# Last feed-forward stage: low parts of the turned activations taken on TensorE and ScalarE, the residual added on GpSimd

## The diff under test

ScalarE copies the high part as before. TensorE then multiplies minus the identity (f32r) by the high part and accumulates onto the turned values in their bank, so that the low part remains there, and ScalarE copies it out; VectorE's two subtractions go. The turns are written as matmuls with `is_transpose` so that the bank can be accumulated on. The down product takes its twelve products with the high part first and waits for the low part only ahead of the last six. The f32 product of the identity with X goes; ScalarE copies the down product to `y_in`, and GpSimd adds X and writes `o`.

```diff
 # ScalarE, order in step s: output, silu, x_T, h_T, magnitude, then new:
+            def x_low_part(t):
+                e.wait_ge(x_left, t + 1)
+                e.activation(flat(xqT[:, t % 2, 1]), xt[:, 0:D], ACT.Copy).then_inc(x_low, 1)
+            def h_low_part(t):
+                e.wait_ge(h_left, t + 1)
+                e.activation(flat(hqT[:, t % 2, 1]), ht[:].rearrange("p a t -> p (a t)")[:, 0:HPAD], ACT.Copy
+                             ).then_inc(h_low, 1)
...
-                e.activation(o[:, t % 2, :], yp[:, 0:D], ACT.Copy).then_inc(o_ready, 1)
+                e.activation(y_in[:, t % 2, :], yp[:, 0:D], ACT.Copy).then_inc(o_ready, 1)
...
                 if has_chain(s):
                     magnitude(s)
+                if is_tile(s - 1):
+                    h_low_part(s - 1)
+                if is_tile(s + 2):
+                    x_low_part(s + 2)
                 if is_tile(s + LEAD + 1):
                     normalise(s + LEAD + 1)
 # VectorE: x_rest and h_rest, between measure(s) and round_off(s), go
-                if is_tile(s + 2):
-                    x_rest(s + 2)
-                if is_tile(s - 1):
-                    h_rest(s - 1)
 # GpSimd, after finish(s)
+            def residual(t):
+                e.wait_ge(o_ready, t + 1)
+                if t >= 2:
+                    e.wait_ge(stored[t % 2], 16 * (t // 2))
+                e.tensor_tensor(o[:, t % 2, :], y_in[:, t % 2, :], X[:, t, :], ALU.add).then_inc(y_ready, 1)
 # TensorE
+            def left_of_x(t):
+                e.wait_ge(x_high, t + 1)
+                e.matmul(xt[:, 0:D], minus[:], flat(xqT[:, t % 2, 0]), start=False, stop=True, skip_group_check=True
+                         ).then_inc(x_left, 1)
+            def left_of_hidden(t):
+                e.wait_ge(h_high, t + 1)
+                e.matmul(ht[:, 0, :], minus[:], flat(hqT[:, t % 2, 0])[:, 0:BLK], start=False, stop=True,
+                         skip_group_check=True)
+                e.matmul(ht[:, 1, 0:HPAD - BLK], minus[:], flat(hqT[:, t % 2, 0])[:, BLK:HPAD], start=False, stop=True,
+                         skip_group_check=True).then_inc(h_left, 1)
...
             def down(t):
-                e.wait_ge(h_low, t + 1)
                 if t >= 1:
                     e.wait_ge(o_ready, t)
-                for c in range(FIC):
-                    n = P if c < FIC - 1 else LAST
-                    for i, (hi, wi) in enumerate(((0, 0), (0, 1), (1, 0))):
-                        e.matmul(yp[:, 0:D], hqT[0:n, t % 2, hi, c, :], wd[0:n, wi, c, :],
-                                 start=(c == 0 and i == 0), stop=False)
-                e.matmul(yp[:, 0:D], ident[:], X[:, t, :], start=False, stop=True).then_inc(yp_ready, 1)
+                for hi, wi in ((0, 0), (0, 1), (1, 0)):
+                    if hi == 1:
+                        e.wait_ge(h_low, t + 1)
+                    for c in range(FIC):
+                        n = P if c < FIC - 1 else LAST
+                        mm = e.matmul(yp[:, 0:D], hqT[0:n, t % 2, hi, c, :], wd[0:n, wi, c, :],
+                                      start=(hi == 0 and wi == 0 and c == 0), stop=(hi == 1 and c == FIC - 1))
+                mm.then_inc(yp_ready, 1)
...
                 if is_tile(s + 1):
                     up_of(s + 1)
                 if is_tile(s - 1):
+                    left_of_hidden(s - 1)
+                if is_tile(s + 2):
+                    left_of_x(s + 2)
+                if is_tile(s - 1):
                     down(s - 1)
```

More of the change, by code:

```diff
@@ L1944, in fp4_feed_forward @@
         xqT, hqT = sb("xqT", [P, 2, 2, KC, P], F32R), sb("hqT", [P, 2, 2, FIC, P], F32R)
-        act, o = sb("act", [P, 2, FI]), sb("o", [P, 2, D])
+        act, o, y_in = sb("act", [P, 2, FI]), sb("o", [P, 2, D]), sb("y_in", [P, 2, D])
+        minus = sb("minus", [P, P], F32R)
         gate, up = pb("gate", [P, 2, BLK]), pb("up", [P, 2, BLK])
@@ L1953, in fp4_feed_forward @@
             "gate_ready", "up_ready", "act_ready", "yp_ready", "o_ready", "padded"))
+        minus_ready, x_left, h_left, y_ready = (sem(s) for s in ("minus_ready", "x_left", "h_left", "y_ready"))
         stored = [sem(f"stored{k}") for k in range(2)]
@@ L2019, in output @@
                 if t >= 2:
-                    e.wait_ge(stored[t % 2], 16 * (t // 2))
-                e.activation(o[:, t % 2, :], yp[:, 0:D], ACT.Copy).then_inc(o_ready, 1)
+                    e.wait_ge(y_ready, t - 1)
+                e.activation(y_in[:, t % 2, :], yp[:, 0:D], ACT.Copy).then_inc(o_ready, 1)
             normalise(0)
@@ L2073, in measure @@
                                 ).then_inc(v_ready, 1)
[L2075 to L2083, removed]
             def round_off(s):
@@ L2130, in finish @@
                                     ).then_inc(hq_ready, 1)
+            def residual(t):
[3 more added lines that the diff above has]
+                e.tensor_tensor(o[:, t % 2, :], y_in[:, t % 2, :], X[:, t, :], ALU.add).then_inc(y_ready, 1)
+            e.wait_ge(padded, 1)
+            e.tensor_scalar(minus[:], ident[:], -1.0, None, ALU.mult).then_inc(minus_ready, 1)
             for s in STEPS:
@@ L2134, in _ @@
                     finish(s)
+                if is_tile(s - 2):
+                    residual(s - 2)
         @block.tensor
@@ L2142, in turn_x @@
                 for c in range(KC):
-                    mm = e.transpose(xt[:, c * P:(c + 1) * P], xq[:, (t - LEAD) % 2, c * P:(c + 1) * P], ident[:])
+                    mm = e.matmul(xt[:, c * P:(c + 1) * P], xq[:, (t - LEAD) % 2, c * P:(c + 1) * P], ident[:],
+                                  start=(c == 0), stop=True, is_transpose=True, skip_group_check=True)
                 mm.then_inc(xt_ready, 1)
+            def left_of_x(t):
[8 more added lines that the diff above has]
+                         skip_group_check=True).then_inc(h_left, 1)
             def product(ps, t, first):
@@ L2172, in turn_hidden @@
                 for c in range(FIC):
-                    mm = e.transpose(ht[:, c // 4, (c % 4) * P:(c % 4 + 1) * P], hq[:, t % 2, c * P:(c + 1) * P],
-                                     ident[:])
+                    mm = e.matmul(ht[:, c // 4, (c % 4) * P:(c % 4 + 1) * P], hq[:, t % 2, c * P:(c + 1) * P], ident[:],
+                                  start=(c % 4 == 0), stop=True, is_transpose=True, skip_group_check=True)
                 mm.then_inc(ht_ready, 1)
             def down(t):
-                e.wait_ge(h_low, t + 1)
                 if t >= 1:
                     e.wait_ge(o_ready, t)
-                for c in range(FIC):
-                    n = P if c < FIC - 1 else LAST
-                    for i, (hi, wi) in enumerate(((0, 0), (0, 1), (1, 0))):
-                        e.matmul(yp[:, 0:D], hqT[0:n, t % 2, hi, c, :], wd[0:n, wi, c, :],
-                                 start=(c == 0 and i == 0), stop=False)
-                e.matmul(yp[:, 0:D], ident[:], X[:, t, :], start=False, stop=True).then_inc(yp_ready, 1)
+                for hi, wi in ((0, 0), (0, 1), (1, 0)):
[6 more added lines that the diff above has]
+                mm.then_inc(yp_ready, 1)
+            e.wait_ge(minus_ready, 1)
             for s in STEPS:
@@ L2202, in _ @@
             for t in range(NT):
-                e.wait_ge(o_ready, t + 1)
+                e.wait_ge(y_ready, t + 1)
                 e.dma_start(y[t], o[:, t % 2, :]).then_inc(stored[t % 2], 16)
```

## What the kernel has to compute

```python
def fp4_quant_dequant(x):                  # blocks of 16 along the last dim
    scale = maximum(max(abs(xb)) / 6.0, 1e-12)
    idx = searchsorted(_MID, abs(xb / scale))
    return _GRID[idx] * sign(xn) * scale
def fp4_linear(x, w):
    return einsum('bsk,nk->bsn', fp4_quant_dequant(x), fp4_quant_dequant(w))
# _L1_ffn_ref: 256 -> 704 -> 256
gate = fp4_linear(x, w_gate); y = fp4_linear(x, w_up)
h = silu(gate) * y
return fp4_linear(h, w_down)
# and in reference():
x = x + _L1_ffn_ref(_layernorm(x, axis=-1), L1_ffn_w_gate, L1_ffn_w_up, L1_ffn_w_down)
```

## The kernel as it stood

| quantity | value |
|---|---|
| time, median of 3 runs | 1496.04 us (1493.7 to 1500.88) |
| time of the profiled execution | 1497.83 us |
| its span | 1496.0 us |
| window 1300 to 1350 us (last stage): PE / PEld / DVE / ACT / POOL busy | 49.91 / 45.79 / 46.72 / 20.97 / 15.02 us |
| granted TensorE clock in that window | 1.00 |
| window 1480 to 1496 us: PE / PEld / DVE / ACT / POOL busy | 10.12 / 8.63 / 3.00 / 1.79 / 1.39 us |
| granted TensorE clock in that window | 0.74 |

### Its profile

One profiled execution on the slowest core, in us unless ns is written; L12 is line 12 of the kernel. 1 busy time (PEld: TensorE's weight loads), 2 busy tenths in 40 slices (PEclk: granted clock), 3 DMA queues, 4 the chain that ended last, 5 costly groups with the idle time before them and its releaser, 6 DMA issues. The chain is left out here.

```text
span 1496.0 us, 26604 instructions
## 1 busy us (share of the span) xinstructions
PE 1251.9 (84%) x7225; PEld 921.9 (62%) x7249; DVE 987.8 (66%) x3809; ACT 716.1 (48%) x1321; POOL 529.2 (35%) x545
## 2 busy tenths in 40 slices
PE   5756999997554999999999622599999959999998
PEld 3323555546543888888888511245555458999997
DVE  6365888825496555555555252688888279999995
ACT  4435888874105233332233143388888744444442
POOL 5342354420033444544445332213343303233231
PEclk9977999996586999999999955599999979999998
DMA  7847534202912332233323268434441000000000
GB/s 213 152 157 201 121 93 118 57 2 93 313 52 76 51 51 49 49 50 52 53 49 49 36 182 172 113 87 97 99 101 40 2 1 12 18 19 19 15 19 18
DMA packets 121166, 117.80 MB, mean 79 GB/s; under 512 B 23492, under 2 KB 110444, under 8 KB 121068
## 3 DMA queue, kind: packets, MB, share of 16 engines
q1 hardware_dynamic: 104256, 96.17, 24.4%
q0 software_dynamic: 13824, 18.88, 7.7%
q10 hardware_dynamic: 2988, 1.58, 0.5%
HBM read 78.42 MB, written 37.39 MB: 77 GB/s over the span
## 5 line engine op out<-in xcount | busy, mean ns | idle before, releaser
L1094 DVE CUSTOM_DVE_ANT_0 a_PS<-a_PS,a_raw 128x154 f32<-128x154 f32 x1024 | 291.9, 349 | 92.9 <-PE a_PS L812 90.9
L1061 ACT ACTIVATE a_E<-a_PS 128x512 f32<-128x512 f32 x320 | 188.7, 592 | 52.2 <-PE a_PS L851 31.4
L812 PEld LDWEIGHTS a_PS<-a_K,a_QS 96*128 96x128 bf16 x1024 | 85.0, 104 | 163.8 <-DVE a_rmax L1094 85.7
L812 PE MATMUL a_PS<-a_K,a_QS 96*128 96x154 bf16 x1024 | 143.0, 248 | 37.0 <-DVE a_rmax L1094 26.1
L1690 POOL DMA_INDIRECT acc_dram<-e_y,e_row_out x72 | 114.0, 1583 | 168.8 <-DVE e_y L1824 160.1
L1094 DVE DVE_READ_ACCUMULATOR2_ANT a_rmax<- 128x1 f32 x1024 | 143.7, 140 | 0.0
L1752 PE MATMUL e_yp<-m_W,e_hidT 128*128 x576 | 136.4, 380 | 0.8 <-ACT e_hidT L1787 0.8
L1752 PEld LDWEIGHTS e_yp<-m_W,e_hidT 128*128 128x128 f32 x576 | 103.9, 190 | 12.3 <-issue 1.2
L1733 PE MATMUL e_h<-e_W1high,e_xgT 128*128 x288 | 109.3, 420 | 1.0 <-DVE e_xgT L1810 1.0
L1733 PE MATMUL e_h<-e_W2high,e_xgT 128*128 x288 | 102.5, 397 | 6.8 <-DVE e_W2low L1804 6.8
L1787 ACT ACTIVATE e_hidT<-e_ht 128x512 f32<-128x512 f32 x72 | 43.0, 598 | 129.0 <-PE e_ht L1743 129.0
(11 more groups left out here) (270 smaller groups left out, 2925.2 us busy)
## 6 DMA issues: line engine op xcount, KB each, us to landing
query_parts<-a_parts SPq DMA_DIRECT2D x96, 128.0 KB
a_QS<-query_parts SPq DMA_DIRECT2D x48, 192.0 KB, 2.9
a_QS<-query_parts SPq DMA_DIRECT2D x48, 128.0 KB, 2.9
a_raw<-in_mask SPq DMA_DIRECT2D x14, 308.0 KB, 4.4
X<-in_x SPq DMA_DIRECT2D x4, 1024.0 KB, 11.5
W<-in_w1T SPq DMA_DIRECT2D x8, 512.0 KB, 7.7
xn_dram<-r_xn SPq DMA_DIRECT2D x8, 512.0 KB, 3.0
m_W<-in_w2T SPq DMA_DIRECT2D x8, 512.0 KB, 10.2
```

The lines of the kernel that those rows point to most:

```text
L812: mm = e.matmul(S1[:, v % 2, i * SK:(i + 1) * SK], QS[0:ROWS, k, h, t * P:(t + 1) * P], K[0:ROWS, b % 2, h, :], start=(i == 0), stop=True, ...
L1061: e.activation(E[:, g % 2, j + 1, :], S2[:, G % 3, :], ACT.Exp).then_inc(exp_done, 1)
L1094: mx = e.tensor_tensor_reduce(s, s, M1[:, k, t, :], 1.0, -3e38, ALU.add, ALU.max, rmax[:, k, t, h:h + 1])
```

## Timing with the edit

Run time went up by 0.85%.

| quantity | before | after |
|---|---|---|
| time, median of 6 runs each | 1495.73 us (1492.64 to 1500.88) | 1507.89 us (1507.18 to 1510.75) |
| ratio to before, 95% interval | | 1.0085 [1.0066, 1.0105] |
| time of the profiled execution; its span | 1497.83; 1496.0 us | 1510.75; 1508.9 us |
| window 1300 to 1350 us: PE / PEld / DVE / ACT / POOL busy | 49.91 / 45.79 / 46.72 / 20.97 / 15.02 us | 50.00 / 44.85 / 40.10 / 26.41 / 18.44 us |
| granted TensorE clock in that window | 1.00 | 1.00 |

A forecast was written before the change was run, and what follows sets the result against it. TensorE's queue was taken as the bound: -0.30 (wait) - 0.32 (f32 residual) + 0.51 (new products) = -0.11 us a step, 3.4 us over some 31 steps, so 1492.5 us, range 1486 to 1501.

The forecast's parts named there:

- TensorE's own queue bounds the step: Last stage, 7.98 us a step: TensorE works almost without a break, so its queue sets the step time.
- one wait of 0.30 us on top: Ahead of the down product, TensorE waits for ScalarE's copy and VectorE's subtraction; the change removes this, -0.30 us a step.
- The new products need 0.51 us: Three added f32r products of 512, 256 and 256 columns on TensorE: 0.23 + 0.14 + 0.14 = 0.51 us a step.
- The low part hides behind twelve down products: In the down product, ScalarE's 0.82 us copy of the low part is covered by about 1.7 us of twelve products.
- The f32 residual gives back 0.32 us: Removing the f32 product of the identity with X saves TensorE 0.32 us of issue a step.
- The failed step: Down product: 256-column products issued every 0.14 us, 2.54 us for 18; the sum has no term for their new order.
- the sum: TensorE's change per step in the last stage: -0.30 - 0.32 + 0.51 = -0.11 us, giving 7.87 us.
- a tail that comes out about even: The kernel's tail gains an overlap and pays a GpSimd addition, about even.
- The way to slower that was named: New products cost full latency, 1.0 us instead of 0.51, ending at 1508 us; chance of slower by over 0.5%: 0.12.
- VectorE's relief worth little: VectorE's relief of 1.4 us is mostly worth nothing, since TensorE remains the bound.
- GpSimd with room: GpSimd, like ScalarE, has room for the additions the change gives it; no time was charged a step.

## Review

### Why the prediction was wrong

The prediction was 1492.5 us, practically no change, with 1486 to 1501 as its range; the kernel takes 1507.9, against 1495.7 before. The main cause is the order of the down product's eighteen matmuls. The last chunk of the 704 hidden values has 64 rows; the old order kept its three products together, the new one sets each behind five products over 128 rows. TensorE pays 0.19 us at each passage between the two row counts, and a step has six of them instead of two. That makes the down product 3.31 us instead of 2.54, +0.77 us in each of 28 full steps (steps with a gate, an up and a down product). With this order put into the old kernel alone, the step grew from 7.98 to 8.74 us and the time from 1497.8 us, the old kernel's in the same rounds, to 1522.3; with the three 64-row products put side by side in the changed kernel, the time was 1493.3 us; with the changed order kept but all products run over 128 rows, 1494.6 us. The runs show the price of a passage, and not what happens inside TensorE. The Trainium skill, in "TensorEngine Tiling (Array Packing)", section "Tiling Modes", says that changing the tiling mode, not just the tile, drains TensorE. The traces agree, if a 64-row product counts as another mode, which no run here shows: a 64-row load behind a 128-row product has 0.14 us of idle time before it, where the down product's loads have none once all its products run over 128 rows.

Point by point:

- TensorE's own queue bounds the step, with one wait of 0.30 us on top: right, and the wait is gone after the change. But the prediction had TensorE working "almost without a break" but for that wait, and overlooked pauses that have no releaser: 0.27 us a step at the two passages of the kernel before (2.6 and 2.5 us in 19 steps).
- The new products need 0.51 us: right, 0.51 measured. The low part hides behind twelve down products: right, its copy ends about 1.0 us after the first of them is issued.
- The f32 residual gives back 0.32 us: right, and about 0.1 us more, because the gate product's loads behind it went from 2.01 to 1.91 us.
- The failed step: the down product was left out of the sum, as eighteen products at 0.14 us each whatever their order. The 0.14 was a mean of two prices, 0.12 us for a load behind a product of its own row count (2.16 us for eighteen) and 0.19 us more at a passage. The diff showed that the order of the chunks changes and that the last chunk has another row count (`n = P if c < FIC - 1 else LAST`); neither was priced. With that term the sum is -0.11 + 0.77 = +0.66 us a step, less the 0.1 above, near the measured +0.53. The spans of the two profiled executions differ by 12.9 us. The 28 full steps make 14.6 of it (223.6 us before, 238.3 after, from the first of their gate products to the gate product behind them); they begin 1.1 us earlier after the change, and what follows them is 0.6 us shorter, so the forecast of a tail that comes out about even was near.
- The way to slower that was named, new products that do not pipeline, gave 1508 us, very near the result, but by a mechanism that did not happen: they were issued in 0.51 us. A matching total is no support for a mechanism.
- VectorE's relief worth little, GpSimd with room: right for this kernel, but incomplete. GpSimd had the time, yet its addition starts together with VectorE's tensor_scalar on the block maxima, which takes 0.77 us instead of 0.19. In the changed kernel this is hidden, since VectorE waits 1.56 us a step for the magnitude. Once the passages are gone, VectorE's chain with these 0.77 us in it limits the step at 8.02 us. With the passages gone and the addition moved to another place, the tensor_scalar took 0.19 us again and the kernel 1490.3 us, ratio to before 0.9961 [0.9937, 0.9986]. The Trainium skill, in "SBUF — State Buffer", section "SBUF: two separate sides", describes a port pair that some VectorE instructions share with GpSimd, and that the first to start holds for its whole instruction. The direction agrees; whether this tensor_scalar takes the pair, no run here shows. By the recorded spans, of which GpSimd's are rough, the tensor_scalar ended only 0.05 us after the addition, where a full wait followed by its own 0.19 us would have ended 0.14 us later; the lengthened tensor_tensor, with the addition moved, ended 0.16 us before the end that a full wait would give.

### What to carry to other kernels

When a diff reorders matmuls, list the row counts of the sequence and count the places where they change; keep short last chunks side by side, or pad them with zeros, which here made the down product cheaper still (2.16 us instead of 2.54), though not the step, which VectorE held. A mean issue interval over a mixed group holds such passages, so take the price from runs of equal products. When work goes to GpSimd, look which VectorE instruction will run beside it, even where both engines have idle time.

### What the runs showed of the hardware that was not expected

- A passage between products over 128 and over 64 rows costs TensorE 0.19 us (0.38 us for two, 1.15 us for six), in either kernel. Products over 128 rows are issued every 0.12 us (2.16 us for eighteen of 256 columns, at the granted clock of 1.00), so a half-empty product between full ones costs about four times a full one (0.12 + 2 x 0.19 = 0.50 us).
- A GpSimd tensor_tensor of 0.73 us lengthened a VectorE tensor_scalar that ran beside it from 0.19 to 0.77 us, and in another place a VectorE tensor_tensor from 1.16 to 1.56 us.
